# A graph attention layer with residual and layer norm: one score step of every second chunk has its leaky rule in PSUM

### What is the reference?

```python
feats, f_self, f_other = h @ kernel, h @ attention_kernel, h @ attention_kernel_2   # per head
scores = einsum('hbnd,hbdm->hbnm', f_self, f_other)
masked = a * scores
masked = where(masked >= 0, masked, 0.2 * masked) / sqrt(16)
masked = masked + where(a == 0, -1e9, 0)
attn = softmax(masked, axis=-1) * where(a == 0, 0, 1)
node = relu(attn @ feats + bias)             # heads side by side: 64 features
out = layernorm(x + node)
```

### What was edited?

Step 19 of every second chunk (of the 24 steps of chunk 1, 4, 7, ...: 8 steps in all) no longer goes through the scores' banks and Prelu. With s the shifted scores, the leaky rule is max(s, 0.2 s) = 0.8 (max(s, 0) + s / 4). TensorE writes s into the wide banks in slot 30; VectorE replaces it there by max(s, 0) + mask; TensorE adds s / 4 in slot 32, with a copy of the keys that is scaled by 0.25 and made by GpSimd once a graph; and ScalarE takes Exp straight from the wide banks, with 0.8 in its scale. The Exp of tile 9 is thereby two instructions, 1024 columns each. The wide banks are taken from slot 30 until this Exp has been done, and `top_slots` keeps four slots free of wide halves.

```diff
-    VE_STEPS = ()
+
+    BLENDS = ((), (19,), ())
+
+    BLEND_AT = {19: (30, 32)}
+    BLENDED = sorted(BLEND_AT)
...
+            return uses + [(BLEND_AT[u][0], "blend", (i, u)) for u in BLENDS[c]]
...
-        VE_WORK = {"x_t": 20, "q_k": 31, "values": 25}
+        VE_WORK = {"blend": 12, "x_t": 20, "q_k": 31, "values": 25}
...
-            held = {SLOTS * i + at + n for i in range(first // SLOTS, last // SLOTS + 1) for at, _, _ in own_uses(i)
-                    for n in range(HOLD)}
+            held = {SLOTS * i + at + n for i in range(first // SLOTS, last // SLOTS + 1) for at, kind, _ in own_uses(i)
+                    for n in range(4 if kind == "blend" else HOLD)}
...
+            uses[i] += [(BLEND_AT[u][1], "blend_add", (i, u)) for u in BLENDS[i % CPG]]
...
+            def make_quarter(g):
+                for h in range(HEADS):
+                    gp.wait_ge(stacks_landed[h], 16 * 12 * (g + 1))
+                if g >= 2:
+
+                    gp.wait_ge(blend_full, blends(STEPS * CPG * (g - 1)))
+                for d, u in enumerate(BLENDED):
+                    m0, rows = u // 2 * TILE, rows_of(u // 2)
+                    last = gp.tensor_scalar(k_quarter[:, g % 2, d, :, 0:rows],
+                                            k_stack[:, g % 2, u % 2 * 2:u % 2 * 2 + 2, m0:m0 + rows], 0.25, 1.0,
+                                            ALU.mult, ALU.mult)
+                last.then_inc(quarter_ready, 1)
...
-                    act.wait_ge(*leaky_of(STEPS * k + u))
+                    if u not in BLENDS[k % CPG]:
+                        act.wait_ge(leaky_by_act, plain(STEPS * k + u) + 1)
                 if 2 * mt in POOL_STEPS[k % CPG] or 2 * mt + 1 in POOL_STEPS[k % CPG]:
                     act.wait_ge(mask_added, pool_adds(k, 2 * mt + 1))
-                act.activation(both, both, ACT.Exp, scale=SCALE).then_inc(probs_ready, 1)
+                blended = [u for u in (2 * mt, 2 * mt + 1) if u in BLENDS[k % CPG]]
+                if not blended:
+                    act.activation(both, both, ACT.Exp, scale=SCALE).then_inc(probs_ready, 1)
+                else:
+                    u = blended[0]
+                    other = exps[m, at + 1 - u % 2, :, 0:width(k)]
+                    act.activation(other, other, ACT.Exp, scale=SCALE)
+                    act.wait_ge(blend_full, blends(STEPS * k + u) + 1)
+                    if STEPS * k + u >= EXPS:
+
+                        act.wait_ge(attended_done, (STEPS * k + u) // 2 - EXPS // 2 + 1)
+                    act.activation(exps[m, at + u % 2, :, 0:width(k)], wide[m, :, 0:width(k)], ACT.Exp,
+                                   scale=0.8 * SCALE).then_inc(probs_ready, 1)
...
-                    if u not in VE_STEPS:
-                        act.wait_ge(scores_full, g + 1)
+                    if u not in BLENDS[k % CPG]:
+                        act.wait_ge(scores_full, plain(g) + 1)
                         if g >= EXPS:
 
                             act.wait_ge(attended_done, g // 2 - EXPS // 2 + 1)
-                        act.activation(exps[m, g % EXPS, :, 0:width(k)], scores[m, g % 2, :, 0:width(k)],
+                        act.activation(exps[m, g % EXPS, :, 0:width(k)], scores[m, plain(g) % 2, :, 0:width(k)],
                                        ACT.Prelu, alpha=SLOPE).then_inc(leaky_by_act, 1)
...
+            def blend(k, u):
+                m, n = slice(0, rows_of(u // 2)), width(k)
+                ve.wait_ge(mask_turned[k % 2], 16 * CT * (k // 2 + 1))
+                ve.wait_ge(wide_full, use_no["blend", (k, u)])
+                ve.scalar_tensor_tensor(wide[m, :, 0:n], wide[m, :, 0:n], 0.0,
+                                        mask_t[m, k % 2, u // 2, 0:n].rearrange("m (a n) -> m a n", a=1).to_broadcast(
+                                            [rows_of(u // 2), 2, n]), ALU.max, ALU.add).then_inc(wide_read, 1)
...
+                if no - 1 in blend_of:
+
+                    pe.wait_ge(probs_ready, TILES * blend_of[no - 1][0] + blend_of[no - 1][1] // 2 + 1)
+                if kind == "blend":
+                    k, u = arg
+                    for j in range(2):
+                        last = score_product(k, u, j, wide, k_stack[:, par(k), u % 2 * 2 + j], u // 2 * TILE, True, True)
...
+            def score_product(k, u, j, into, keys, m0, start, stop):
+                rows, n0 = rows_of(u // 2), k % CPG * CHUNK
+                return pe.matmul(into[0:rows, j, 0:width(k)], keys[:, m0:m0 + rows],
+                                 q_stack[:, par(k), u % 2 * 2 + j, n0:n0 + width(k)], start=start, stop=stop,
+                                 skip_group_check=True)
+
+            def blend_add(k, u):
+                pe.wait_ge(quarter_ready, k // CPG + 1)
+                pe.wait_ge(wide_read, use_no["blend", (k, u)])
+                for j in range(2):
+                    last = score_product(k, u, j, wide, k_quarter[:, par(k), BLENDED.index(u), j], 0, False, True)
+                last.then_inc(blend_full, 1)
...
-                    if g >= 2:
-                        pe.wait_ge(*leaky_of(g - 2))
-                    rows, m0, n0, n = rows_of(mt), mt * TILE, c * CHUNK, width(k)
-                    for j in range(2):
-                        h = 2 * pair + j
-                        into = scores[0:rows, g % 2, j, 0:n]
-                        if u not in POOL_STEPS[c]:
-                            pe.matmul(into, eye_b[0:rows, 0:rows], mask_t[0:rows, k % 2, mt, 0:n],
-                                      start=True, stop=False, skip_group_check=True)
-                        last = pe.matmul(into, k_stack[:, p, h, m0:m0 + rows], q_stack[:, p, h, n0:n0 + n],
-                                         start=u in POOL_STEPS[c], stop=True, skip_group_check=True)
-                    last.then_inc(scores_full, 1)
+                    if u not in BLENDS[c]:
+                        if plain(g) >= 2:
+                            pe.wait_ge(leaky_by_act, plain(g) - 1)
+                        rows, n = rows_of(mt), width(k)
+                        for j in range(2):
+                            if u not in POOL_STEPS[c]:
+                                pe.matmul(scores[0:rows, plain(g) % 2, j, 0:n], eye_b[0:rows, 0:rows],
+                                          mask_t[0:rows, k % 2, mt, 0:n], start=True, stop=False,
+                                          skip_group_check=True)
+                            last = score_product(k, u, j, scores[:, plain(g) % 2], k_stack[:, p, 2 * pair + j], mt * TILE,
+                                                 u in POOL_STEPS[c], True)
+                        last.then_inc(scores_full, 1)
```

More of the change, by code:

```diff
@@ L60, in graph_attention_resnorm @@
         k_stack = sb("k_stack", [ROWS, 2, HEADS, N], BF16)
+        k_quarter = sb("k_quarter", [ROWS, 2, len(BLENDED), 2, TILE], BF16)
         values = sb("values", [TILE, 2, TILES, HEADS, 32])
@@ L132, in graph_attention_resnorm @@
         leaky_by_act = sem("leaky_by_act")
-        leaky_by_ve = sem("leaky_by_ve")
+        quarter_ready = sem("quarter_ready")
+        blend_full = sem("blend_full")
         probs_ready = sem("probs_ready")
@@ L177, in own_uses @@
                 uses += [(X_T_AT, "x_t", g + 2)]
-            return uses
+            return uses + [(BLEND_AT[u][0], "blend", (i, u)) for u in BLENDS[c]]
         SLOT, WIDE_TOP, NARROW_TOP = 12, 13, 7
-        VE_WORK = {"x_t": 20, "q_k": 31, "values": 25}
+        VE_WORK = {"blend": 12, "x_t": 20, "q_k": 31, "values": 25}
         VE_WORK_AT = {SUMS_AT: 7, FINISH_AT + 1: 10, SHIFTS_AT: 7, STATISTICS_AT: 12}
@@ L217, in graph_attention_resnorm @@
         for i in range(CHUNKS):
+            uses[i] += [(BLEND_AT[u][1], "blend_add", (i, u)) for u in BLENDS[i % CPG]]
             uses[i].sort(key=lambda use: use[0])
         def in_wide(kind):
-            return kind in ("x_t", "q_k", "values", "top_wide")
+            return kind in ("blend", "x_t", "q_k", "values", "top_wide")
         use_no = {}
@@ L226, in graph_attention_resnorm @@
                 ("finish", CHUNKS - 1)]:
-            counts[in_wide(kind)] += 1
-            use_no[kind, arg] = counts[in_wide(kind)]
+            if kind != "blend_add":
+                counts[in_wide(kind)] += 1
+                use_no[kind, arg] = counts[in_wide(kind)]
+        blend_of = {use_no["blend", (k, u)]: (k, u) for k in range(CHUNKS) for u in BLENDS[k % CPG]}
         early_tops = [(t, h) for h in range(2) for t in range(2)] + [(2, 0), (2, 1)]
@@ L257, in pool_adds, with blends, plain @@
                     if k >= 0 else 0)
-        def leaky_of(g):
-            by_ve = len(VE_STEPS) * (g // STEPS) + sum(at <= g % STEPS for at in VE_STEPS)
-            return (leaky_by_ve, by_ve) if g % STEPS in VE_STEPS else (leaky_by_act, g + 1 - by_ve)
+        def blends(g):
+            k, u = divmod(g, STEPS)
+            return sum(len(BLENDS[i % CPG]) for i in range(k)) + sum(at < u for at in BLENDS[k % CPG])
+        def plain(g):
```

(21 more changed lines are left out.)

### Where does the old version spend its time?

The page is one execution under the profiler, slowest core; times in us unless marked ns, Lnnn a source line. Parts: engine busy times, 40 slices in busy tenths (PEclk is TensorE's granted clock), DMA queues, the critical chain, the costliest instruction groups (busy, mean ns, idle before and its releaser), DMA issues. The chain is left out here.

```text
span 1134.8 us, 17135 instructions
## 1 busy us (share of the span) xinstructions
PE 1034.2 (91%) x5696; PEld 349.6 (31%) x5760; DVE 842.0 (74%) x1921; ACT 1046.6 (92%) x874; POOL 875.0 (77%) x722
## 2 busy tenths in 40 slices
PE   5698999999999999999999999999999999999874
PEld 3122333333333333333333233333333333233211
DVE  3876778887788778887788877887788877777501
ACT  2078999999999999999999999999999999999996
POOL 6554876978879878779769788798787797787674
PEclk9588999999999999999999999999999999999998
DMA  7791742637625466536536386254665365333000
GB/s 185 203 281 41 167 117 102 173 70 204 161 38 158 85 173 162 137 84 134 162 104 173 69 206 162 31 167 87 170 162 128 93 133 149 106 61 57 17 5 14
DMA packets 216744, 139.83 MB, mean 123 GB/s; under 512 B 197360, under 2 KB 198512, under 8 KB 216656
## 3 DMA queue, kind: packets, MB, share of 16 engines
q1 hardware_dynamic: 214112, 137.44, 48.3%
q10 hardware_dynamic: 2544, 1.29, 0.6%
HBM read 78.28 MB, written 3.07 MB: 72 GB/s over the span
## 5 line engine op out<-in xcount | busy, mean ns | idle before, releaser
L437 POOL TENSOR_TENSOR exps<-exps,mask_t 128x1024 f32<-128x1024 f32 (+3 forms) x248 | 518.5, 2093 | 198.7 <-ACT exps L600 191.7
L600 ACT ACTIVATE exps<-scores 128x1024 f32<-128x1024 f32 (+3 forms) x576 | 552.3, 1010 | 40.7 <-PE scores L970 39.2
L557 ACT ACTIVATE exps<-exps 128x2048 f32<-128x2048 f32 (+3 forms) x288 | 542.1, 1883 | 7.8 <-POOL exps L437 3.4
L633 DVE CUSTOM_DVE_ANT_0 masked_out<-turn,mask 128x1024 bf16<-128x1024 f32 (+1 forms) x368 | 449.9, 1223 | 120.3 <-PE turn L873 108.9
L970 PE MATMUL scores<-q_stack,k_stack 108*128 108x512 bf16 (+3 forms) x1152 | 394.0, 377 | 20.0 <-ACT exps L600 11.7
L873 PE MATMUL turn<-k_stack,q_stack 96*128 96x512 bf16 (+1 forms) x1128 | 364.1, 385 | 42.0 <-DVE halves L633 20.0
L898 PE MATMUL attended<-exps,values 128*32 128x512 f32 (+3 forms) x2304 | 303.0, 596 | 2.9 <-ACT exps L557 2.9
L642 DVE CUSTOM_DVE_ANT_0 masked_out<-turn,mask 128x476 bf16<-128x476 f32 (+1 forms) x368 | 239.2, 650 | 49.6 <-PE turn L873 44.5
L968 PE MATMUL scores<-mask_t,eye_b 128*128 128x512 bf16 (+3 forms) x592 | 222.5, 376 | 7.0 <-ACT exps L600 7.0
L873 PEld LDWEIGHTS turn<-k_stack,q_stack 96*128 96x128 bf16 (+1 forms) x1128 | 96.1, 100 | 323.8 <-DVE halves L633 118.7
L970 PEld LDWEIGHTS scores<-q_stack,k_stack 108*128 108x128 bf16 (+1 forms) x1152 | 108.5, 101 | 180.4 <-ACT exps L600 70.4
(11 more groups left out here) (90 smaller groups left out, 367.7 us busy)
## 6 DMA issues: line engine op xcount, KB each, us to landing
adj_in<-in_adj_dram SPq DMA_DIRECT2D x88, 750.0 KB, 5.8
q_stack<-part SPq DMA_DIRECT2D x192, 46.9 KB, 2.1
k_stack<-part SPq DMA_DIRECT2D x168, 46.9 KB, 2.1
adj_in<-in_adj_dram SPq DMA_DIRECT2D x8, 468.8 KB
x_in<-in_x_dram SPq DMA_DIRECT2D x8, 352.0 KB
residual<-in_x_dram SPq DMA_DIRECT2D x16, 128.0 KB
out_dram<-normed SPq DMA_DIRECT2D x16, 128.0 KB
mask_t<-mask SPq DMA_TRANSPOSE x96, 4.2
```

What stands on the lines that cost most here:

```text
L437: gp.tensor_tensor(exps[m, g % EXPS, :, 0:n], exps[m, g % EXPS, :, 0:n], mask_t[m, k % 2, mt, 0:n].rearrange("m (a n) -> m a n", a=1).to_b ...
L557: act.activation(both, both, ACT.Exp, scale=SCALE).then_inc(probs_ready, 1)
L600: act.activation(exps[m, g % EXPS, :, 0:width(k)], scores[m, g % 2, :, 0:width(k)], ACT.Prelu, alpha=SLOPE).then_inc(leaky_by_act, 1)
L633: ve.tensor_tensor_reduce(out=masked_out[n, 0, 0:2 * CHUNK], in0=wide[n, :, :].rearrange("n b m -> n (b m)"), in1=mask[n, k % 2, t, 0:2 * ...
```

### What were the times without the change?

| | |
|---|---|
| median of 3 runs | 1133.37 us (1132.95 to 1134.56) |
| profiled execution, its own time | 1136.73 us |
| its span | 1134.8 us |
| ScalarE busy | 1046.6 us (92%), 874 instructions |
| TensorE busy | 1034.2 us (91%), 5696 matmuls |
| VectorE busy | 842.0 us (74%) |
| GpSimd busy | 875.0 us (77%) |
| mean granted clock of TensorE | 0.975 of full |

### What was predicted before the run?

ScalarE was taken to bound the kernel where the change acts. Saving 0.85 us against 1.7 us of idling costs 0.85 us in seven graphs, and the last gains 0.85: +5 us, so 1138 us, 8 times in 10 within 1129 to 1146.

### What happened to the run time?

Slower: a run takes 1.6% more time than it did.

The changed kernel took 1152.7 us (median of 4 runs, 1148.14 to 1155.46) against 1133.2 us before: ratio 1.0165, 95% interval 1.0136 to 1.0194, 19 us slower. The profiled execution took 1148.14 us (span 1146.2 us), the fastest of the four; in the other three the mean granted clock was 0.963 to 0.966 instead of its 0.975.

What follows compares the result with a forecast made beforehand.

Steps and rivals of the forecast that it cites:

- the sum: Per graph: 1.7 us of ScalarE idling less 0.85 saved, net cost 0.85 us in seven graphs; the last keeps its gain.
- ScalarE bounds the kernel in second chunks: In a second chunk ScalarE is busy 51.61 of 52.20 us, so every microsecond of its work counts.
- Saved: 0.85 us a graph: On ScalarE in second chunks: a Prelu of about 0.9 us removed, some 0.07 us given back by splitting the Exp.
- The bunch leaves ScalarE idle for about 1.4 us at the boundary: Before the third chunk's first scores: a 5.0 us chain of displaced maxima against 3.6 us of ScalarE work left.
- 0.3 us for small waits: Some 0.3 us where the split Exp waits for the s / 4 product and the next chunk's second step comes late.
- The rival: Bunched maxima run within ScalarE's lead of two steps, whole 7 us won: 1126.5 us; faster by over 0.2% given 0.23.

### Why was the prediction wrong?

The forecast was 1138 us, 1129 to 1146, and slower; the kernel took 1152.7 us. The direction was right, the size was not: +5 us was forecast and +19 measured. Two steps failed: most of the saving that was counted on did not come through, and the granted clock of TensorE, which fell behind new waits, was not in the sum.

The main cause of the loss is the hold on the wide banks. The change occupies them for four slots and until ScalarE's Exp has read them. This pushes two of the wide maxima (those for the next graph's first chunk) back, into a bunch of three that starts only at that Exp and stands ahead of the next chunk's scores. The kernel before, given only that order and that one wait, with every Prelu in place, took 1150.79 us: a ratio of 1.0144, where the changed kernel has 1.0165. The order without the wait took 1140.33 us (1.0066). The loss came in two ways, longer graphs and falls of TensorE's clock, and the kernel before with the order and the wait shows both: 134.1 us a graph instead of 132.4, and four falls.

Point by point:

- *ScalarE bounds the kernel in second chunks (51.61 of 52.20 us busy).* True, but TensorE was close behind (49.45 us busy), and this was not priced. See the next point.
- *Saved: 0.85 us a graph, the Prelu less the split of the Exp.* This step failed, in seven of the eight graphs. Only 0.31 us came through, 7.08 against 7.39 us between the same two Prelus. TensorE had as many matmuls as before, and with one Prelu less above them the scores of the next two steps come too late. Those of step 20 stand behind TensorE's wait for VectorE's copy of the shifts, which grew from 0.79 to 1.29 us. Those of step 21 stand behind the two matmuls of the blend, so that two Prelus start 1.31 us apart (549.90 and 551.21), not 0.9. With the displaced maxima left out of both kernels the blend gained nothing measurable: 132.1 against 132.2 us a graph. Only in the last graph, where no maxima run beside it, did the saving come as forecast: 6.36 against 7.22 us, 0.86 us.
- *The bunch leaves ScalarE idle for about 1.4 us at the boundary.* This mechanism and its size held: 1.39 us. The same wait was 0.48 us in the kernel before with only its maxima in the changed order, and 1.41 us when the bunch there also had to wait for the Exp, so it needs both.
- *0.3 us for small waits.* Too small. The third chunk shows further waits of 0.20, 0.30 and 0.65 us, as TensorE and VectorE work off their lag; from its start to the next graph's first chunk it took 43.11 us against 42.59. With the two points above a graph takes 1.6 us more where the sum had 0.85, so about 11 us in seven graphs, of which the last graph won 1.3 back (from the seventh graph's third chunk to the last one's it took 128.64 against 129.95 us).
- *Not in the sum at all: TensorE's clock.* The sum took every matmul at full clock, without a reason given. TensorE's wait for the copy of the shifts grew from 0.79 to 1.29 us, since step 19's four matmuls no longer stand ahead of the shifts' product while VectorE is busy with a wide maximum, and a wait of 1.13 us stands inside the bunch. Behind these waits the granted clock fell to 1.2 GHz four times in the profiled execution, and a graph with one fall takes 135.5 us or more instead of 134.0. When repeated products filled part of both waits, no fall was left in the profiled execution, a graph took 134.1 us still, and the time was 1145.16 us (1.0087 against 1.0165). By these medians the falls are worth about 9 us (0.0078 x 1133; the intervals allow 4 to 14), nearly half of the loss; the four falls of the profiled execution, the fastest of its four, cost 6.2 us. The Trainium skill, TensorE: Matmul & The Clock Gate, section "A second HAM failure mode: psum-queue depth-cycling", tells of a kernel in which frequent short idle times between groups of matmuls made the clock go back and forth between its two levels. The trace agrees in kind, with single falls behind waits of 1.13 to 1.49 us. Such a wait is not enough, though: in the kernel before with only the maxima in the changed order, TensorE waited 1.13 us inside the bunch in all seven graphs of the profiled execution, and the clock never fell there.

The rival, that the bunch fits into ScalarE's lead and the whole 7 us are won, did not come about. Moving the third wide half behind the first scores did not help either (1149.99 us): the wait of 1.39 + 0.20 us became 1.29 + 0.46 us. So the place of this one half is not the point. The late start is: it is what the added wait for the Exp changed, from 0.48 to 1.41 us.

Two things stay open: why the clock falls in one graph and not in the next, which has the same waits, and how many falls the executions had that were not profiled. Their mean clock, 0.963 to 0.966 against 0.975, only says that it was lower for longer.

### What carries over to other kernels?

When an engine at 99% hands one instruction's work to an engine at 95%, the gain is bounded by the second one's slack right there (0.31 us won beside the maxima, 0.86 us without them): lay its instructions between the two nearest handovers side by side before counting a microsecond. A shared buffer that is held longer costs more than its hold: ask what is pushed behind the release, how long the in-order queue needs to work it off, and whose input stands at its end. And look at the granted clock in windows of a few microseconds: a new wait of about 1 us on TensorE can cost more behind it than in it.

### What did the runs show of the hardware?

- Four of the kernels timed here show stretches at 1.2 GHz in mid-kernel, after waits of TensorE of 1.11 to 1.49 us, though not in every graph. A window of 4 us that holds one whole reads 0.57 or 0.58, so a stretch lasts about 3.4 us ((1 - 0.57) x 4 x 2, an estimate), and it costs the graph 1.5 to 1.7 us. Where the waits at the same places were filled to 0.85 us (1.04 in one graph) and 0.33 us, none followed, and none followed seven waits of 1.13 us in the kernel before with only its maxima in the changed order.
- More matmuls made the kernel faster: eight more short products and four more narrow ones at TensorE's waits brought the changed kernel from a ratio of 1.0165 to 1.0087.
- Two Exps of 1024 columns, the second read from PSUM, took 0.95 and 0.90 us from start to start (552.13, 553.08, 553.98), against 1.80 us for one of 2048 (549.02 to 550.82 in the kernel before): the split cost 0.05 us.
